# One fused layer on one core: a new order of steps on all engines, three runs of fill products of eight, and fifteen steps on another engine

## The edit

All five lists get another order; no step's code is changed. Of the eight runs of fills (12, 30, 6, 16, 6, 5, 5 and 13 products, 93 in all) three remain (13, 25 and 13, 51 in all). These steps go to another engine:

| from, to | steps |
|---|---|
| VectorE to GpSimd | scale_w.1.1, scale_w.3.0, scale_d.2, a_mul.2.0 |
| GpSimd to VectorE | scale_x.1.0, scale_x.3.0, a_mul.3.1 |
| VectorE to ScalarE | unturn_x.0.1, unturn_x.1.0, unturn_w.3.0, diag.2, diag.3 |
| ScalarE to VectorE | unturn_x.3.0, unturn_x.3.1, diag.0 |

The diff, cut to its core:

```diff
 PE_ORDER = steps_of("""
-    warm.0.12 turn_wmax.0.0 turn_wmax.0.1 turn_xmax.0.2 turn_xmax.0.3 turn_dmax.0.0 turn_xmax.0.0 turn_xmax.0.1
...
-    warm.1.30 turn_x.0.0 turn_wmax.1.3 turn_x.0.1 turn_cols turn_xmax.1.2 turn_xmax.1.3 turn_xmax.1.0 turn_w.0.0
-    turn_xmax.1.1 spread_ws.0 turn_w.0.1 warm.2.6 up_mm.0.2 spread_s.1 spread_r.1 up_mm.0.3 turn_wmax.2.0
-    turn_wmax.2.1 up_mm.0.0 turn_wmax.2.2 up_mm.0.1 turn_wmax.2.3 warm.3.16 turn_amax.0.0 turn_x.1.0 turn_amax.0.1
...
-    spread_sr2.0 turn_w.1.0 turn_w.1.1 warm.4.6 up_mm.1.2 up_mm.1.3 turn_wmax.3.0 up_mm.1.0 up_mm.1.1 turn_wmax.3.1
-    spread_r.2 turn_a.0 turn_wmax.3.2 spread_s.2 spread_dws.0 warm.5.5 turn_d.0 turn_amax.1.0 turn_wmax.3.3
-    turn_amax.1.1 warm.6.5 down_mm.0.3 down_mm.0.2 turn_dmax.2.0 down_mm.0.0 turn_dmax.2.1 turn_xmax.3.2 turn_x.2.0
-    turn_x.2.1 down_mm.0.1 spread_sr2.1 warm.7.13 turn_w.2.0 spread_ws.2 spread_dws.1 turn_xmax.3.3 turn_xmax.3.0
...
-    gate.1.0.0.1 gate.1.0.1.1 gate.1.0.2.1 turn_y.2.3 gate.1.0.3.1 gate.1.1.0.0 gate.1.1.1.0 gate.1.1.2.0 spread_sr2.3
-    gate.1.1.3.0 gate.1.1.0.1 gate.1.1.1.1 gate.1.1.2.1 gate.1.1.3.1 turn_y.2.2 gate.1.2.0.0 gate.1.2.1.0 gate.1.2.2.0
-    turn_y.2.0 gate.1.2.3.0 turn_y.2.1 gate.1.2.0.1 gate.1.2.1.1 gate.1.2.2.1 turn_a.3 gate.1.2.3.1 spread_dws.3
-    turn_d.3 down_mm.3.3 down_mm.3.2 gate.1.3.0.0 gate.1.3.1.0 gate.1.3.2.0 down_mm.3.0 down_mm.3.1 gate.1.3.3.0
-    gate.1.3.0.1 gate.1.3.1.1 gate.1.3.2.1 gate.1.3.3.1 gate.2.0.0.0 gate.2.0.1.0 gate.2.0.2.0 gate.2.0.3.0
-    gate.2.0.0.1 gate.2.0.1.1 turn_y.3.3 gate.2.0.2.1 gate.2.0.3.1 gate.2.1.0.0 gate.2.1.1.0 sum.1 gate.2.1.2.0
-    gate.2.1.3.0 gate.2.1.0.1 deep.0.0 deep.0.1 sumsq.1 fold.0.0 fold.0.1 turn_y.3.2 gate.2.1.1.1 gate.2.1.2.1
-    gate.2.1.3.1 turn_y.3.0 sum.2 gate.2.2.0.0 gate.2.2.1.0 gate.2.2.2.0 sumsq.2 gate.2.2.3.0 gate.2.2.0.1
-    gate.2.2.1.1 gate.2.2.2.1 gate.2.2.3.1 gate.2.3.0.0 gate.2.3.1.0 wide.0.0 wide.0.1 turn_y.3.1 turn_h.0.0
-    turn_h.0.1 gate.2.3.2.0 gate.2.3.3.0 gate.2.3.0.1 deep.1.0 deep.1.1 fold.1.0 fold.1.1 gate.2.3.1.1 gate.2.3.2.1
...
-    gate.3.3.0.0 gate.3.3.1.0 deep.4.0 deep.4.1 fin_y.0.0 fold.4.0 fold.4.1 gate.3.3.2.0 gate.3.3.3.0 gate.3.3.0.1
-    deep.5.0 deep.5.1 gate.3.3.1.1 fold.5.0 fold.5.1 gate.3.3.2.1 fin_y.0.1 gate.3.3.3.1 fin_y.0.2 fin_g.0.0 fin_g.0.1
-    fin_g.0.2 fin_y.0.3 fin_y.1.0 fin_g.0.3 fin_y.1.1 fin_g.1.0 fin_g.1.1 fin_y.1.2 fin_y.1.3 fin_y.2.0 fin_g.1.2
-    fin_g.1.3 fin_g.2.0 fin_y.2.1 fin_y.2.2 fin_g.2.1 fin_y.2.3 fin_y.3.0 fin_g.2.2 fin_g.2.3 fin_g.3.0 fin_y.3.1
...
+    warm.0.13 turn_wmax.0.0 turn_wmax.0.1 turn_wmax.0.2 turn_wmax.0.3 turn_xmax.0.2 turn_xmax.0.3 turn_xmax.0.0
+    turn_xmax.0.1 turn_dmax.0.0 spread_r.0 turn_wmax.1.0 spread_s.0 turn_wmax.1.1 turn_wmax.1.2 warm.1.25
+    turn_xmax.1.2 turn_x.0.0 turn_xmax.1.3 turn_xmax.1.0 turn_dmax.0.1 turn_xmax.1.1 turn_cols turn_wmax.1.3
...
+    warm.2.13 turn_wmax.2.0 turn_wmax.2.1 turn_wmax.2.2 turn_wmax.2.3 turn_x.1.0 turn_amax.0.0 spread_ws.1
...
+    gate.1.0.2.1 gate.1.0.3.1 gate.1.1.0.0 gate.1.1.1.0 gate.1.1.2.0 gate.1.1.3.0 gate.1.1.0.1 turn_y.2.3 spread_sr2.3
+    gate.1.1.1.1 gate.1.1.2.1 gate.1.1.3.1 gate.1.2.0.0 gate.1.2.1.0 gate.1.2.2.0 gate.1.2.3.0 gate.1.2.0.1
+    gate.1.2.1.1 gate.1.2.2.1 gate.1.2.3.1 turn_y.2.2 gate.1.3.0.0 gate.1.3.1.0 gate.1.3.2.0 gate.1.3.3.0 turn_a.3
+    gate.1.3.0.1 gate.1.3.1.1 turn_y.2.0 turn_d.3 gate.1.3.2.1 gate.1.3.3.1 spread_dws.3 turn_y.2.1 down_mm.3.3
+    down_mm.3.2 down_mm.3.0 gate.2.0.0.0 gate.2.0.1.0 gate.2.0.2.0 gate.2.0.3.0 down_mm.3.1 gate.2.0.0.1 gate.2.0.1.1
+    gate.2.0.2.1 gate.2.0.3.1 gate.2.1.0.0 gate.2.1.1.0 gate.2.1.2.0 gate.2.1.3.0 gate.2.1.0.1 turn_y.3.3 gate.2.1.1.1
+    gate.2.1.2.1 gate.2.1.3.1 gate.2.2.0.0 gate.2.2.1.0 gate.2.2.2.0 gate.2.2.3.0 gate.2.2.0.1 gate.2.2.1.1
+    gate.2.2.2.1 sum.1 turn_y.3.2 gate.2.2.3.1 gate.2.3.0.0 gate.2.3.1.0 gate.2.3.2.0 deep.0.0 deep.0.1 sumsq.1
+    fold.0.0 fold.0.1 turn_y.3.0 gate.2.3.3.0 gate.2.3.0.1 gate.2.3.1.1 sum.2 turn_y.3.1 gate.2.3.2.1 gate.2.3.3.1
+    sumsq.2 wide.0.0 wide.0.1 turn_h.0.0 gate.3.0.0.0 turn_h.0.1 gate.3.0.1.0 gate.3.0.2.0 gate.3.0.3.0 deep.1.0
+    deep.1.1 gate.3.0.0.1 fold.1.0 fold.1.1 gate.3.0.1.1 sum.3 wide.1.0 sumsq.3 wide.1.1 turn_h.1.0 gate.3.0.2.1
+    turn_h.1.1 gate.3.0.3.1 gate.3.1.0.0 gate.3.1.1.0 deep.2.0 deep.2.1 gate.3.1.2.0 fold.2.0 fold.2.1 gate.3.1.3.0
+    gate.3.1.0.1 gate.3.1.1.1 sum.4 gate.3.1.2.1 gate.3.1.3.1 gate.3.2.0.0 sumsq.4 wide.2.0 wide.2.1 turn_h.2.0
+    gate.3.2.1.0 turn_h.2.1 gate.3.2.2.0 gate.3.2.3.0 gate.3.2.0.1 gate.3.2.1.1 deep.3.0 deep.3.1 gate.3.2.2.1
+    fold.3.0 fold.3.1 gate.3.2.3.1 sum.5 wide.3.0 sumsq.5 wide.3.1 turn_h.3.0 gate.3.3.0.0 turn_h.3.1 gate.3.3.1.0
+    gate.3.3.2.0 gate.3.3.3.0 deep.4.0 deep.4.1 gate.3.3.0.1 fold.4.0 fold.4.1 gate.3.3.1.1 deep.5.0 deep.5.1
+    fin_y.0.0 fold.5.0 fold.5.1 gate.3.3.2.1 fin_y.0.1 gate.3.3.3.1 fin_g.0.0 fin_y.0.2 fin_g.0.1 fin_g.0.2 fin_y.0.3
+    fin_g.0.3 fin_y.1.0 fin_g.1.0 fin_y.1.1 fin_g.1.1 fin_y.1.2 fin_y.1.3 fin_y.2.0 fin_g.1.2 fin_g.1.3 fin_g.2.0
...
 ACT_ORDER = steps_of("""
-    norm.0 xsum.1 row_s.0 row_r.0 xsum.2 quant_x.0.0 quant_x.0.1 norm.1 quant_w.0.0 quant_w.0.1 unturn_w.0.0
-    scale_rows row_ws.0 row_s.1 row_r.1 xsum.3 silu.0.0 silu.0.1 quant_x.1.0 quant_x.1.1 norm.2 quant_w.1.0
-    quant_w.1.1 unturn_x.1.1 row_sr2.0 row_ws.1 unturn_w.1.1 unturn_w.1.0 quant_a.0 silu.1.0 row_r.2 unturn_a.0
...
-    y_out.0.1 quant_x.3.0 quant_x.3.1 tanh.0.0 quant_w.3.0 unturn_x.3.0 row_ws.3 quant_w.3.1 tanh.0.1 unturn_x.3.1
...
-    rows.4.1 rows.5.0 rows.5.1 diag.0 tanh.3.3 osum.0 osum.1 rescale.0.0 rescale.0.2 rescale.0.1 osum.2 rescale.1.1
-    rescale.1.0 rescale.1.2 osum.3 rescale.2.2 rescale.2.0 rescale.2.1 rescale.3.1 rescale.3.2""")
+    norm.0 xsum.1 row_r.0 row_s.0 quant_x.0.0 quant_x.0.1 norm.1 quant_w.0.0 quant_w.0.1 unturn_w.0.0 xsum.2 row_r.1
+    row_ws.0 unturn_x.0.1 row_s.1 xsum.3 silu.0.0 silu.0.1 quant_x.1.0 quant_x.1.1 norm.2 quant_w.1.0 unturn_x.1.0
+    quant_w.1.1 row_sr2.0 unturn_x.1.1 unturn_w.1.0 unturn_w.1.1 row_ws.1 scale_rows row_r.2 row_s.2 quant_a.0
...
+    rows_h.2.0 rows_h.2.1 gelu.2 rows.3.0 rows.3.1 rows_h.3.0 rows_h.3.1 gelu.3 tanh.3.0 rows.4.0 tanh.3.1 tanh.3.2
+    rows.4.1 rows.5.0 rows.5.1 diag.2 tanh.3.3 osum.0 diag.3 rescale.0.0 osum.1 rescale.0.2 rescale.0.1 osum.2
+    rescale.1.1 rescale.1.0 rescale.1.2 osum.3 rescale.2.2 rescale.2.0 rescale.2.1 rescale.3.1 rescale.3.2""")
 DVE_ORDER = steps_of("""
...
-    unturn_x.0.1 cols xmax.1.2 xmax.1.3 xmax.1.0 stats.2 xmax.1.1 smooth.1 unturn_w.0.1 factors.1 up.0.2 scale_w.1.1
...
-    scale_w.3.0 amax.2.0 down.1.0 amax.2.1 smooth2.2 scale_x.3.1 row_x.3 dmax.3.0 row_w.3 down.1.1 factors2.2 dmax.3.1
-    ystats.1.0 unturn_w.3.0 scale_d.2 row_d.2 unturn_w.3.1 row_a.2 up.3.2 unturn_d.2 up.3.3 unturn_a.2 up.3.0 down.2.3
-    up.3.1 down.2.2 amax.3.0 down.2.0 ystats.2.0 down.2.1 amax.3.1 smooth2.3 ystats.2.1 factors2.3 scale_a.3 row_a.3
...
-    var.5 thb.3 shift.3 t1.3 th.4 bt diag.2 diag.3 sigmoid.3 diag.1 osums.0 centre_o.0.0 ostats.0 centre_o.0.1
-    centre_o.0.2 centre_o.0.3 out.0.3 osums.1 ostats.1 centre_o.1.0 centre_o.1.1 centre_o.1.2 centre_o.1.3 osums.2
-    centre_o.2.0 ostats.2 out.1.3 centre_o.2.1 centre_o.2.2 osums.3 centre_o.2.3 ostats.3 centre_o.3.0 centre_o.3.1
-    centre_o.3.2 centre_o.3.3 out.2.3 out.3.0 out.3.3""")
...
+    unturn_x.0.0 wmax.1.3 smooth.1 unturn_w.0.1 dmax.0.1 factors.1 stats.2 cols scale_x.1.0 up.0.2 up.0.3 up.0.0
...
+    scale_x.3.0 scale_x.3.1 down.1.1 smooth2.2 row_x.3 row_w.3 factors2.2 dmax.3.0 ystats.1.0 row_d.2 unturn_x.3.0
+    unturn_w.3.1 row_a.2 dmax.3.1 unturn_d.2 unturn_x.3.1 up.3.2 up.3.3 up.3.0 unturn_a.2 up.3.1 down.2.3 down.2.2
+    amax.3.0 ystats.2.0 a_mul.3.1 down.2.0 amax.3.1 smooth2.3 down.2.1 factors2.3 ystats.2.1 scale_a.3 row_a.3 row_d.3
...
+    shift.1 t1.1 th.2 lhs.4 centre.4 squares.4 thb.2 var.4 shift.2 t1.2 th.3 lhs.5 centre.5 squares.5 var.5 thb.3
+    shift.3 t1.3 th.4 sigmoid.2 bt diag.0 sigmoid.3 diag.1 osums.0 centre_o.0.0 ostats.0 centre_o.0.1 centre_o.0.2
+    centre_o.0.3 out.0.3 osums.1 centre_o.1.0 centre_o.1.1 ostats.1 centre_o.1.2 centre_o.1.3 osums.2 out.1.3
+    centre_o.2.0 ostats.2 centre_o.2.1 centre_o.2.2 osums.3 centre_o.2.3 ostats.3 centre_o.3.0 centre_o.3.1
+    centre_o.3.2 out.2.3 out.3.0 centre_o.3.3 out.3.3""")
 POOL_ORDER = steps_of("""
-    rstd.0 root.0 rstd.1 scale_w.0.0 scale_w.0.1 root.1 rstd.2 scale_x.1.0 scale_x.1.1 scale_w.1.0 a_mul.0.0 a_mul.0.1
-    root2.0 scale_a.0 rstd.3 root.2 scale_d.0 a_mul.1.0 scale_x.2.0 a_mul.1.1 scale_w.2.1 scale_w.2.0 root2.1
-    add_x.0.3 add_x.0.2 scale_d.1 add_x.0.0 add_x.0.1 scale_a.1 rstd1.0.0 root.3 add_beta.0.3 add_x.1.3 scale_x.3.0
-    root2.2 scale_w.3.1 add_x.1.2 add_beta.0.2 add_x.1.0 add_x.1.1 add_beta.0.0 rstd1.1.0 scale_a.2 add_beta.0.1
-    add_beta.1.3 add_beta.1.2 add_beta.1.0 a_mul.3.0 add_x.2.3 a_mul.3.1 add_x.2.2 rstd1.2.0 add_x.2.0 add_x.2.1
```

(36 more changed lines are left out.)

50 lines of the change are left out of this document (37 added, 13 removed).

## The computation

```python
def _smooth_quant_linear(x, w):                       # x [T, D], w [O, D]
    s = sqrt(max(absmax(x, 0), EPS) / max(absmax(w, 0), EPS)); s = max(s, EPS)
    xs, ws = x / s, w * s
    x_scale, w_scale = max(absmax(xs, -1), EPS) / 127, max(absmax(ws, -1), EPS) / 127
    return clip(round(xs / x_scale)) @ clip(round(ws / w_scale)).T * x_scale * w_scale.T

def _expert_forward(xe, guw, dw):
    gate, up = split(_smooth_quant_linear(xe, guw), 2, -1)
    return _smooth_quant_linear(silu(gate) * up, dw)

def _L0_ffn_ref(x, ...):
    thought = layer_norm(x)[:, -1, :] @ agg_w + agg_b
    for _ in range(4):
        thought = thought + gelu(layer_norm(thought) @ d1_w + d1_b) @ d2_w + d2_b
    broadcast = (thought @ bc_w + bc_b)[:, None, :]
    return layer_norm(x + sigmoid(x @ gate_w + gate_b) * broadcast)

x = x + tanh(g_xattn) * experts(layernorm(x), guw, dw)      # one expert per batch
x = x + tanh(g_ffn) * _L0_ffn_ref(layernorm(x), ...)
```

## The kernel as it stood

| | us |
|---|---|
| median of 3 runs (lowest, highest) | 262.54 (260.42, 262.76) |
| the profiled execution's own time | 262.47 |
| span of its profile | 260.7 |
| mean granted TensorE clock in it | 0.965 of full |
| busy: TensorE, its weight loads, VectorE, ScalarE, GpSimd | 222.7, 163.7, 174.2, 145.8, 138.7 |
| chain of waits: TensorE, GpSimd, issue, ScalarE, VectorE, DMA | 42%, 16%, 12%, 8%, 7%, 7% |

### Its profile

The page is one execution under the profiler, slowest core; times in us unless marked ns, Lnnn a source line. Parts: engine busy times, 40 slices in busy tenths (PEclk is TensorE's granted clock), DMA queues, the critical chain, the costliest instruction groups (busy, mean ns, idle before and its releaser), DMA issues.

```text
span 260.7 us, 4938 instructions
## 1 busy us (share of the span) xinstructions
PE 222.7 (85%) x1794; PEld 163.7 (63%) x1794; DVE 174.2 (67%) x405; ACT 145.8 (56%) x272; POOL 138.7 (53%) x133
## 2 busy tenths in 40 slices
...
DMA packets 12455, 27.08 MB, mean 104 GB/s; under 512 B 992, under 2 KB 3088, under 8 KB 11536
## 3 DMA queue, kind: packets, MB, share of 16 engines
...
## 4 chain that ended last, share of the span: by engine, by line
PE 42%; POOL 16%; issue 12%; ACT 8%; DVE 7%; DMA 7%; SPq 5%; POOLq 1%; DVEq 0%; ACTq 0%
PE bank L1226 18%; PE bank L1250 5%; PE bank L1277 5%; POOL X L546 4%; PE bank L1117 4%; DMA X<-in_x_dram 4%; PE bank L1199 3%; DMA W<-in_fside_BxS2xS_dram 3%; SPq L417 2%; PE bank L1177 2%; ACT XN L589 2%; ACT XQ L616 2%; POOL X L509 2%; POOL A L486 2%; POOL A L540 2%
## 5 line engine op out<-in xcount | busy, mean ns | idle before, releaser
L1226 PE MATMUL bank<-YT,GATE 128*128 128x256 f32 x256 | 62.9, 385 | 0.2 <-issue 0.2
L1226 PEld LDWEIGHTS bank<-YT,GATE 128*128 128x128 f32 x256 | 46.0, 190 | 7.7 <-issue 2.5
L788 DVE TENSOR_REDUCE MX<-bank 128x4 f32<-128x512 f32 x48 | 31.2, 682 | 4.8 <-PE bank L1117 4.7
L468 POOL TENSOR_TENSOR RSB<-VAR,NHALF 128x4 f32<-128x4 f32 x5 | 5.1, 1013 | 44.3 <-DVE VAR L985 44.3
L1123 PE MATMUL bank<-IDENT 128*128 128x512 f16 x93 | 23.8, 410 | 3.1 <-POOL IDENT L464 2.1
L509 POOL TENSOR_TENSOR X<-X,Z 128x512 f32<-128x512 f32 x16 | 20.5, 1295 | 4.1 <-DVE Z L935 4.1
L468 POOL TENSOR_TENSOR S<-RT,HALF 128x4 f32<-128x4 f32 (+1 forms) x8 | 7.8, 969 | 27.4 <-DVE RT L815 27.3
L525 POOL TENSOR_TENSOR X<-X,BET_ROW 128x512 f32<-128x512 f32 x16 | 20.3, 1282 | 0.0
L761 DVE BATCH_NORM_STATS2 ST<-X 128x6 f32<-128x512 f32 x26 | 16.4, 679 | 3.8 <-DMA X<-in_x_dram 3.1
L1123 PEld LDWEIGHTS bank<-IDENT 128*128 128x128 f16 x93 | 9.3, 104 | 14.2 <-issue 2.7
L683 ACT ACTIVATE YTMP<-X,NB,RSTD 128x512 f32<-128x512 f32 x16 | 12.7, 810 | 9.6 <-POOL NB L516 8.2
...
## 6 DMA issues: line engine op xcount, KB each, us to landing
...
```

Of the source, the lines that this page charges most:

```text
L468: pool.tensor_tensor(dst, src, exponent, ALU.pow).then_inc(done, 1)
L788: dve.tensor_reduce(dst, ps[acc.bank[(kind,) + at_]][:, :].rearrange("p (c q) -> p c q", q=P), AX.X, ALU.max, apply_absolute_value=True).t ...
L1226: ins = pe.matmul(ps[acc.bank["gate", b, m]][:, half], GATE[:, c, m * P:(m + 1) * P], YT[b][:, c, half], start=(c == 0), stop=(c == C - 1) ...
```

## Measured

The edit saved 5.5% of the run time.

| | before | after |
|---|---|---|
| median (lowest to highest), us | 261.53 (260.42 to 262.76) | 247.18 (246.84 to 247.40) |
| ratio, 95% interval | | 0.9449, 0.9392 to 0.9506 |
| the profiled execution's own time, us | 262.47 | 247.40 |
| its span, us | 260.7 | 245.6 |
| mean granted TensorE clock | 0.965 | 0.972 |

The kernel became 14.3 us faster, where 3.5 us were forecast.

The account below looks back on a forecast made before the run. Bounds: nearly full VectorE amid short waits to about 104 us, TensorE at 100% from 156 to 247, GpSimd's chain in the tail. Sum: 262.5 - 1.5 (tail) - 1.5 (middle) - 0.5 (front) = 259.0 us, range 254.0 to 264.0.

Parts of the forecast that it names:

- the term for the front: Up to about 104 us: 42 of 93 fills go and VectorE sheds work; 0.5 us counted as won.
- The product scale_d.2: Front: VectorE sheds one scale_d of about 1.2 us, within the 0.5 us counted there.
- Middle: 130-156 us: 14 more gate steps ahead of deep.0 fill TensorE's idle 2.17 and 0.86 us; 1.5 of 3.0 us won.
- The fear that one gate step is too thin a cover behind some folds: Feed-forward chain: the 37 remaining gate steps cover less, one left after some folds where two or three were.
- Tail: Two add_beta tiles, 2.51 us, leave the GpSimd chain for before rsb.5; VectorE keeps its 12.52 us; 1.5 us counted.
- Fills: Front: 42 of 93 fills go; a run of five took 1.08 us on the chain; part of the 0.5 us.
- The way to slower: 40 to 104 us: clock halves some 12 us more, transposes double; about 5 us, giving 266 us; chance of slower 0.18.

## Looking back

### Why the prediction was wrong

The prediction had the direction and missed the size: 259.0 us with a range of 254.0 to 264.0, against 247.2 us.

**The main cause of the outcome.** From the first gate product to the end of the feed-forward chain TensorE has 117 us of work (117.8 before, 116.8 after), and 34 us of tail follow. The change starts this block at 94.4 us instead of 105.5 (11.1 us) and cuts TensorE's idle time in it from 3.1 to 0.9 us. Ahead of the block VectorE now works 80.9 us instead of 85.2 and is idle for 3.4 us instead of 10.3. Order, fewer fills and moves do this together. In the old order leaving out the five late runs of fills gave 262.6 us, the new opening (to about 40 us) 261.7, both 261.2, all against 261.3 to 261.5 for the kernel before. The missing fills are needed: put back into the new order they cost 5.4 us (252.6). The moves are needed: undone in the new order they cost 12.4 us (259.6, so the new order without them and without the late fills is only 1.7 us faster than the kernel before). The four moves of batches 0 and 1 undone cost 3.1 us, through the start, and the eight of batches 2 and 3 about 9.4 (executions of 255.5 to 257.9 us), nearly all through TensorE's block: 5.7 us idle instead of 0.9 and 3 us more of busy time. The moves in the old order were not run, so that the order is needed is argued from VectorE's idle time and not shown. With the new lists up to the first gate steps and the old ones behind them the kernel took 255.5 us, so the front, with the seven moves in it, carries about 6 us and the back 8.3. These sizes overlap and do not add up to 14.3: the lists are matched to each other, and each piece put back or taken alone is also a mismatch.

**The step that failed is the term for the front, the part up to the first gate product: 0.5 us were counted, 11.1 measured.** The prediction looked at VectorE's fullest stretch (12.51 of 13 us, 91 to 104 us) and took the whole front for nearly full; so it saw gain only in work that leaves VectorE or TensorE. Over 10 to 105.5 us VectorE was idle for 10.3 us, and the changed kernel won 6.9 of them. One wait of 2.47 us lay there because the reductions of weights and tokens alternated in VectorE's list, so that it stood for the normalised tokens with three weight tiles due. Rounding the tokens of batch 0 began at 28.7 us and begins at 23.7 now; 4.0 us of that come from VectorE, whose scale for it was ready at 27.7 and is now at 23.7, and 1.0 us from ScalarE, which did xsum.2 first, whose tokens landed at 25.65 us. The rest of the 11.1 us is 4.3 us less of VectorE's work ahead of the block, while it has 3.3 us more in the block, where it has time. The product scale_d.2, which the prediction counted as relief for the front, was not there: in the kernel before it ran in the middle part.

```profile
118.76 1.23 DVE L851 TENSOR_TENSOR DW<-DW,SR_ROW 128x1024 f32<-128x1024 f32 x1 [1.29 <-ACT SR_ROW L594]
```

**Middle, from there to the end of the feed-forward chain: 1.5 us counted, 3.3 measured.** The forecast was that more gate steps would stand ahead of the places where TensorE waited. They do, and the term was too small: idle time fell by 2.2 us and 1.0 us of busy time lies elsewhere, of which 0.43 us is down_mm.1.1, now ahead of the first gate product; the rest was not traced. What was missed is that holes and start go together: with the front early and the back old, TensorE was idle for 6.1 us, 2.7 of them perhaps owed to the place where the two lists were joined. The fear that one gate step is too thin a cover behind some folds did not come true: from 154 to 212 us TensorE was busy for 58.00 of 58.00 us.

**Tail: 1.5 us counted, 0.7 measured** (34.3 to 33.6 us), and by another way for the most part. The two add_beta tiles left the chain as forecast. But with all moves undone, the three diag moves among them, the tail took 34.1 us, and with the other moves undone and these kept 33.5 and 33.6. So some 0.5 of the 0.7 us go with the diag moves. The prediction had VectorE keep all its work there; it lost one diag product of 0.68 us net, and its busy time fell from 25.4 to 24.6 us. GpSimd's busy time fell from 22.7 to 19.7 us, and it waited instead.

**Fills: the rows were read halfway.** "A run of five took 1.08 us on the chain" was true and misleading: in the old order leaving out 45 fills won nothing, and where 16 of them had stood TensorE was idle for 4.93 us. In the new order the same fills cost 5.4 us, since 16 of them then stand ahead of a transpose whose data are ready, which starts 2.8 us later, and 13 hold up another for 2.8 us.

**The way to slower did not come.** The prediction gave it as a clock that halves for 12 us more without the late fills and costs about 5 us. In the changed kernel the mean granted clock is 0.972 against 0.965. In the old order without the late fills the clock did fall: 0.89 against 0.95 over the front, by estimate from these two some 11 us more at 1.2 GHz. That kernel took 0.4% more (1.0007 to 1.0078), 1 us net and not 5: the length was about right and the price was not.
